# Inverting a mixture-of-experts sort for the token index alone, with the gates stored beside the gathered rows

## The diff under test

The inversion carries one value instead of five, T minus the token index, in half floats; a slot that nobody fills reads 0 and gets a padding row. VectorE makes its tables in six operations (block one-hot, token table, four groups of the row one-hot), with the pair of values innermost; ScalarE and GpSimd make none. The matmuls read the row table with a stride. The gate of every token for every expert (0 where not chosen) is made by GpSimd and stored by one DMA as eight columns behind each row of `xn2_rows`, whose rows grow from 512 to 520 floats; the first gather also waits for that store. After each gather VectorE picks the column of the block's expert by a multiply and sum, and the next gather into that buffer and the scaling on ScalarE wait for it. VectorE's loop over the blocks is written out in full.

```diff
...
     EARLY = 13
-    VALUES = 5
+    GROUP = 8
     assert S == P and FB == P // 2 and E * B == P and WCH == weights.shape[2] and WREST == rest_weights.shape[2]
-    xn2_rows = nc.dram_tensor("xn2_rows", (T + P, D), F32).ap()
+    xn2_rows = nc.dram_tensor("xn2_rows", (T + P, D + E), F32).ap()
     with ExitStack() as ctx:
         def sem(name):
...
         x1 = sb("x1", [P, B, D], F32)
         ident = sb("ident", [P, P], F32)
-        row_iota = sb("row_iota", [P, P], BF16)
+        row_pair = sb("row_pair", [P, P, 2], F16)
+        blk_pair = sb("blk_pair", [P, NBLK, 2], F16)
         blk_iota = sb("blk_iota", [P, NBLK], BF16)
         expert_iota = sb("expert_iota", [P, B, E], F32)
-        batch_off = sb("batch_off", [P, TOP_K, B], BF16)
+        token_back = sb("token_back", [P, TOP_K, B], F16)
         row_id = sb("row_id", [P, 1], F32)
-        pad_token = sb("pad_token", [P, 1], F32)
         before_expert = sb("before_expert", [P, E, E], F32)
         before_token = sb("before_token", [P, P], F16)
...
+        blk_hot = sb("blk_hot", [P, NBLK, E], F16)
...
             picked = sb("picked", [P, 2, B, E], F32, b)
             slot_f = sb("slot_f", [P, NA], F32, b)
             slot_i = sb("slot_i", [P, 3, NA], I32, b)
-            slot_hl = sb("slot_hl", [P, 2, NA], F32, b)
-            slot_blk = sb("slot_blk", [P, NA], BF16, b)
-            row_diff = sb("row_diff", [P, NA], F32, b)
-
-            begun = sb("begun", [P, NBLK, E - 1], F16, b)
+            slot16 = sb("slot16", [P, 2, NA], F16, b)
+
+            begun = sb("begun", [P, NBLK, E + 1], F16, b)
             blk_f = sb("blk_f", [P, NBLK + 2], F32, b)
-            gate = sb("gate", [P, NA], F32, b)
-            gate_rest = sb("gate_rest", [P, 2, NA], F32, b)
-            gate_part = sb("gate_part", [P, 3, NA], BF16, b)
-
-            row_off = sb("row_off", [P, NBLK], F32, b)
-            gate_low = sb("gate_low", [P, NBLK], F32, b)
-            hot_row = sb("hot_row", [P, NA, P], BF16, b)
-            hot_blk = sb("hot_blk", [P, NA, NBLK], BF16, b)
-            hot_val = sb("hot_val", [P, NA, VALUES, NBLK], BF16, b)
+            gate = sb("gate", [P, TOP_K, B], F32, b)
+            gate_terms = sb("gate_terms", [P, TOP_K, B, E], F32, b)
+            gate_rows = sb("gate_rows", [P, B, E], F32, b)
+
+            pad_row = sb("pad_row", [P, NBLK], F32, b)
+            hot_row = sb("hot_row", [P, NA // GROUP, P, GROUP], F16, b)
+            hot_blk = sb("hot_blk", [P, NBLK, NA], F16, b)
+            hot_token = sb("hot_token", [P, NBLK, NA], F16, b)
         with ExitStack() as c:
-            xg = sb("xg", [P, 2, D], F32, c)
+            xg = sb("xg", [P, 2, D + E], F32, c)
+            gate_pick = sb("gate_pick", [P, 2, E], F32, c)
             xg_hi = sb("xg_hi", [P, 2, KD, P], F32R, c)
             xg_lo = sb("xg_lo", [P, 2, KD, P], F32R, c)
             act_g = sb("act_g", [P, 2, F], F32, c)
...
             eng.wait_ge(signal, value)
             eng.sem_inc(waits_alone, 1)
-        quarters = [slice(q * NA // 4, (q + 1) * NA // 4) for q in range(4)]
-
-        def hot_times(eng, k, value, n):
-
-            return eng.tensor_tensor(hot_val[:, n, k, :], hot_blk[:, n, :],
-                                     value.unsqueeze(2).to_broadcast([P, n.stop - n.start, NBLK]), ALU.mult)
-
         @block.sync
         def _(sp):
             def batch(r, u):
...
                 if at(r, u, -1):
                     sp.wait_ge(zeros_made, 1)
-                    sp.dma_start(xn2_rows[T:T + P, :], xn2[:, 1, :]).then_inc(pads_stored, 16)
+                    sp.dma_start(xn2_rows[T:T + P, 0:D], xn2[:, 1, :]).then_inc(pads_stored, 16)
+                    sp.dma_start(xn2_rows[T:T + P, D:D + E], xn2[:, 1, 0:E]).then_inc(pads_stored, 16)
                     sp.dma_start(out[T:T + P, :], xn2[:, 1, :]).then_inc(pads_stored, 16)
                 if on(r, u, -2):
                     sp.wait_ge(xn2_done, i - 1)
-                    sp.dma_start(xn2_rows[bass.ds((i - 2) * P, P), :],
+                    sp.dma_start(xn2_rows[bass.ds((i - 2) * P, P), 0:D],
                                  xn2[:, u % 2, :]).then_inc(xn2_stored[u % 2], 16)
             over_batches(sp, batch, 4, 2)
...
             for i in range(0, B, 4):
                 sp.dma_start(out[i * P:(i + 4) * P, :].rearrange("(b p) d -> p b d", p=P),
                              x1[:, i:i + 4, :]).then_inc(x1_stored, 16)
+
+            sp.wait_ge(gate_rows_done, 1)
+            sp.dma_start(xn2_rows[0:T, D:D + E].rearrange("(b p) e -> p b e", p=P),
+                         gate_rows[:, :, :]).then_inc(gates_stored, 16)
...
             def sort_constants():
                 g.memset(ones16[:, :], 1.0).then_inc(const_made, 1)
-                g.iota(row_iota[:, :], [[1, P]], base=0, channel_multiplier=0,
+                g.iota(row_pair[:, :, :], [[1, P], [0, 2]], base=0, channel_multiplier=0,
                        allow_small_or_imprecise_dtypes=True).then_inc(const_made, 1)
                 g.iota(blk_iota[:, :], [[1, NBLK]], base=0, channel_multiplier=0,
                        allow_small_or_imprecise_dtypes=True).then_inc(const_made, 1)
-                g.iota(batch_off[:, :, :], [[0, TOP_K], [P, B]], base=-T, channel_multiplier=0,
+                g.iota(token_back[:, :, :], [[0, TOP_K], [-P, B]], base=T, channel_multiplier=-1,
                        allow_small_or_imprecise_dtypes=True).then_inc(const_made, 1)
-                g.iota(pad_token[:, :], [[0, 1]], base=T, channel_multiplier=1,
+                g.iota(blk_pair[:, :, :], [[1, NBLK], [0, 2]], base=0, channel_multiplier=0,
                        allow_small_or_imprecise_dtypes=True).then_inc(const_made, 1)
                 g.iota(order_base[:, :], [[16, (NBLK + 1) // 2], [0, 2]], base=-16, channel_multiplier=0,
                        allow_small_or_imprecise_dtypes=True).then_inc(const_made, 1)
...
             over_batches(pool, batch, 2, 3)
-            def then(ins):
-                ins.then_inc(split_step, 1)
-                split[0] += 1
-                pool.wait_ge(split_step, split[0])
-
-            split = [0]
+
             pool.wait_ge(gate_done, 1)
-            then(g.tensor_copy(gate_part[:, 0, :], gate[:, :]))
-            then(g.tensor_tensor(gate_rest[:, 0, :], gate[:, :], gate_part[:, 0, :], ALU.subtract))
-            then(g.tensor_copy(gate_part[:, 1, :], gate_rest[:, 0, :]))
-            then(g.tensor_tensor(gate_rest[:, 1, :], gate_rest[:, 0, :], gate_part[:, 1, :], ALU.subtract))
-            then(g.tensor_copy(gate_part[:, 2, :], gate_rest[:, 1, :]))
-
-            for q, n in enumerate(quarters):
-                pool.wait_ge(hot_blk_done, q // 2 + 1)
-
-                for k in (2, 3, 4) if q < 3 else (3, 4):
-                    hot = hot_times(g, k, gate_part[:, k - 2, n], n)
-                hot.then_inc(hot_val_pool, 1)
-
+            for k, hot in enumerate((hot1, hot2)):
+                g.tensor_tensor(gate_terms[:, k, :, :], hot[:, :, :],
+                                gate[:, k, :].unsqueeze(2).to_broadcast([P, B, E]),
+                                ALU.mult).then_inc(gate_terms_done, 1)
+            pool.wait_ge(gate_terms_done, 2)
+            g.tensor_tensor(gate_rows[:, :, :], gate_terms[:, 0, :, :], gate_terms[:, 1, :, :],
+                            ALU.add).then_inc(gate_rows_done, 1)
             pool.wait_ge(slot_token_done, 1)
-            pool.wait_ge(pads_stored, 32)
+            pool.wait_ge(pads_stored, 48)
             pool.wait_ge(xn2_stored[0], 16 * (B // 2))
             pool.wait_ge(xn2_stored[1], 16 * (B // 2))
+            pool.wait_ge(gates_stored, 16)
             for b in range(-3, NBLK + 2):
                 if b + 3 < NBLK:
                     if b >= -1:
                         pool.wait_ge(g_turned, b + 2)
+                        pool.wait_ge(gate_picked, b + 2)
                     g.indirect_dma_start(out=xg[:, (b + 3) % 2, :], out_offset=None, in_=xn2_rows[:, :],
                                          in_offset=bass.IndirectOffsetOnAxis(ap=slot_token[:, b + 3:b + 4], axis=0)
                                          ).then_inc(gathered[(b + 3) % 2], 16)
...
             t.matmul(ps_rank[:, 0:P], totals[:, :], before_batch.rearrange("p b e -> p (b e)"),
                      start=False, stop=True).then_inc(ranked, 1)
+            pe.wait_ge(hot_token_done, 1)
             for n in range(NA):
-                pe.wait_ge(hot_row_done, n + 1)
-                pe.wait_ge(hot_val_act, n + 1)
-                if n % (NA // 2) == 0:
-                    pe.wait_ge(hot_val_done, n // (NA // 2) + 1)
-                if n % (NA // 4) == 0:
-                    pe.wait_ge(hot_val_pool, n // (NA // 4) + 1)
-                mm = t.matmul(ps_inv[:, 0:VALUES * NBLK], hot_row[:, n, :],
-                              hot_val[:, n, :, :].rearrange("p v b -> p (v b)"),
+                if n % GROUP == 0:
+                    pe.wait_ge(hot_row_done, n // GROUP + 1)
```

(117 more changed lines are left out.)

## What the kernel has to compute

```
# x, ctx: (16, 128, 512); mask: (16, 128), True = masked; 8 experts, top 2, F = 192
def _L0_xattn_ref(hidden_states, memory_tokens, memory_mask):
    scores = einsum('bsd,bmd->bsm', hidden_states, memory_tokens) / sqrt(D)
    scores = where(memory_mask[:, None, :], scores, -1e30)
    readout = einsum('bsm,bmd->bsd', softmax(scores), memory_tokens)
    return where(any(memory_mask, -1)[:, None, None], readout, 0)

def moe_forward(x, w_gate_router, w_gate_proj, w_up_proj, w_down_proj):
    scores = einsum('bsd,ed->bse', x, w_gate_router)
    topk_scores, topk_idx = top_k(scores, 2)
    topk_probs = softmax(topk_scores)
    weights = sum(topk_probs[..., None] * one_hot(topk_idx, E), axis=-2)
    hidden = silu(einsum('bsd,efd->bsef', x, w_gate_proj)) * einsum('bsd,efd->bsef', x, w_up_proj)
    return einsum('bsef,edf,bse->bsd', hidden, w_down_proj, weights)

x = x + _L0_xattn_ref(layernorm(x), ctx_2048, mask_BxS2_bk0)
x = x + moe_forward(layernorm(x), ...)
```

## Where the time went without the edit

| what | value |
|---|---|
| time, median of 3 runs | 320.55 us (320.52 to 321.0) |
| the profiled execution, own time | 320.07 us |
| its span in the trace | 318.3 us |
| PE (TensorE) busy | 257.9 us, 81% |
| DVE (VectorE) busy | 181.5 us, 57% |
| POOL (GpSimd) busy | 174.0 us, 55% |
| ACT (ScalarE) busy | 143.0 us, 45% |
| chain that ended last | PE 57%, DVE 21%, issue 7%, DMA 5%, ACT 5%, POOL 2% |

### One profiled run, no edit

How to read it: one execution, slowest core, us unless ns; L and a number is a source line. 1 busy time by engine, 2 the same in 40 slices (tenths; PEclk the granted TensorE clock), 3 DMA queues, 4 the chain that set the end, 5 groups by cost and what they waited for, 6 DMA issues and landing times.

```text
span 318.3 us, 5949 instructions
## 1 busy us (share of the span) xinstructions
PE 257.9 (81%) x1429; PEld 203.4 (64%) x1430; DVE 181.5 (57%) x449; ACT 143.0 (45%) x352; POOL 174.0 (55%) x203
## 2 busy tenths in 40 slices
PE   0887788778878504479999999999999999999940
PEld 0755466456555401268888888888888888888820
DVE  4999999999988789923433333333333333333310
ACT  1784664565464137023444444444444434444420
POOL 6586665566465038233475565666465556656231
PEclk9999999999999655569999999999999999999985
DMA  5986776676521690043676776667667575766533
GB/s 196 376 264 233 258 229 214 227 231 210 206 103 69 234 359 1 7 128 72 122 130 106 136 132 115 124 126 132 112 119 132 108 132 123 132 110 121 68 45 54
DMA packets 24242, 47.68 MB, mean 150 GB/s; under 512 B 3040, under 2 KB 4064, under 8 KB 24224
## 3 DMA queue, kind: packets, MB, share of 16 engines
q0 software_dynamic: 8736, 20.45, 35.6%
q1 hardware_dynamic: 15488, 27.02, 24.8%
HBM read 28.33 MB, written 19.14 MB: 149 GB/s over the span
## 4 chain that ended last, share of the span: by engine, by line
PE 57%; DVE 21%; issue 7%; DMA 5%; ACT 5%; POOL 2%; POOLq 1%; SPq 1%; DVEq 0%; ACTq 0%
PE ps_gu L666 17%; PE ps_y L696 15%; PE ps_gu L672 8%; PE ps_xg L706 7%; DVE xn L895 6%; PE ps_s L559 4%; DVE hot_row L992 3%; DMA out<-y,slot_token 3%; DVE bn_b L842 3%; DVE x L823 2%; PE ps_h L648 2%; ACT xn_t L745 2%; DMA router_w<-router_t 1%; DVE xn L870 1%; ACT ctx_t L743 1%
## 5 line engine op out<-in xcount | busy, mean ns | idle before, releaser
L534 POOL DMA_INDIRECT out<-y,slot_token x39 | 61.8, 1585 | 32.6 <-SPq L407 25.0
L529 POOL DMA_INDIRECT xg<-xn_rows,slot_token x39 | 38.5, 987 | 54.6 <-PE ps_xg L706 47.3
L1048 DVE TENSOR_TENSOR xg_lo<-ps_xg,xg_hi 128x512 fp32r<-128x512 f32 x39 | 27.0, 692 | 69.9 <-ACT xg_hi L803 69.9
L666 PE MATMUL ps_gu<-w_hi,xg_hi 128*128 x156 | 59.8, 383 | 0.0
L666 PE MATMUL ps_gu<-w_lo,xg_hi 128*128 x156 | 53.0, 340 | 0.0
L795 ACT ACTIVATE y<-ps_y,gate_slot 128x512 f32<-128x512 f32 x39 | 26.8, 688 | 44.9 <-PE ps_y L696 43.6
L460 POOL TENSOR_TENSOR w_lo<-w_stage,w_hi 128x512 fp32r<-128x512 f32 (+1 forms) x32 | 41.3, 1292 | 6.5 <-ACT w_hi L726 6.2
L672 PE MATMUL ps_gu<-w_hi,xg_lo 128*128 x156 | 33.8, 339 | 0.0
L1038 DVE TENSOR_TENSOR hid<-act_g,ps_gu 128x128 f32<-128x128 f32 x39 | 11.3, 289 | 36.8 <-ACT act_g L788 36.8
L788 ACT ACTIVATE act_g<-ps_gu 128x192 f32<-128x192 f32 x39 | 12.9, 330 | 41.2 <-PE ps_gu L672 41.2
L706 PE MATMUL ps_xg<-ident,xg 128*128 128x128 f32 x156 | 26.4, 294 | 5.4 <-DMA xg<-xn_rows,slot_token 5.4
(11 more groups left out here) (149 smaller groups left out, 508.9 us busy)
## 6 DMA issues: line engine op xcount, KB each, us to landing
w_stage<-weights SPq DMA_DIRECT2D x32, 256.0 KB, 3.2
xn_rows<-xn SPq DMA_DIRECT2D x17, 256.0 KB, 2.2
x<-x SPq DMA_DIRECT2D x16, 256.0 KB, 2.9
ctx_in<-ctx SPq DMA_DIRECT2D x16, 256.0 KB, 3.2
out<-x SPq DMA_DIRECT2D x4, 1024.0 KB, 8.2
rest_stage<-rest_weights SPq DMA_DIRECT2D x16, 64.0 KB, 2.5
xg<-xn_rows,slot_token POOLq DMA_INDIRECT x39, 3.4
out<-y,slot_token POOLq DMA_INDIRECT x39, 4.8
```

What stands on the lines that cost most here:

```text
L529: g.indirect_dma_start(out=xg[:, (b + 3) % 2, :], out_offset=None, in_=xn2_rows[:, :], in_offset=bass.IndirectOffsetOnAxis(ap=slot_token[: ...
L534: g.indirect_dma_start(out=out[:, :], out_offset=bass.IndirectOffsetOnAxis(ap=slot_token[:, b - 2:b - 1], axis=0), in_=y[:, b % 2, :], in_ ...
L666: t.matmul(ps_gu[:, u % 2, 0:2 * F], xg_hi[:, u % 2, k, :], w[:, bass.ds(e * WGU + k * 2 * F, 2 * F)], start=(k == 0 and w is w_hi), stop= ...
L1048: v_.tensor_tensor(xg_lo[:, v % 2, :, :], ps_xg[:, v % 2, :, :], xg_hi[:, v % 2, :, :].bitcast(F32), ALU.subtract).then_inc(g_lo, 1)
```

## On the chip

Faster: a run takes 3.0% less time than it did.

The changed kernel takes 311.57 us (median of 4 runs, 310.62 to 312.26) against 320.77 us (4 runs, 320.52 to 324.08) for the kernel before; the ratio is 0.9695, with a 95% interval of 0.9653 to 0.9736. It is 3% faster. The time lies within the predicted range of 310.0 to 317.5 us, 2.0 us under the predicted 313.6.

A forecast was written before the change was run, and what follows sets the result against it. One chain from VectorE's tables to the first gather was taken to set the blocks' start, and TensorE to bound the blocks. The first gather issues some 7 us earlier: 320.55 - 7 = 313.6 us, range 310.0 to 317.5.

The forecast's parts named there:

- GpSimd's share was the largest part: Row one-hot before the blocks: 10.2 us go, above all the first 16 operations, 7.56 us against 2.60 beside GpSimd and ScalarE.
- Half floats in pairs go two at a time: VectorE's new tables, 6592 elements per partition: 4 us and done by 121 if so, otherwise at most 8.5 us, by 125.5.
- The gate store as the later of two conditions: Before the first gather: 2048 packets of 32 bytes behind x1's stores take 4 to 8 us, landing at 124 to 127.
- TensorE gets nothing more in the blocks: Blocks: bound by TensorE, to which the change gives nothing more there.
- the pick hides: Blocks: the gate pick is one short VectorE operation in a block in which VectorE mostly idles.
- the low clock: TensorE's low clock before the blocks should end as long after their start as in the kernel before.
- The strongest way to the other side: Tiny packets take over 14 us, or 2080-byte rows slow gathers and hold TensorE: kernel ends at 323 us; slower 0.06.

## Afterwards

### Why the prediction was right in its time, and wrong in one step

**The main cause.** The kernel is 9.2 us faster because the inversion's tables are made in 4.1 us by VectorE alone instead of 14.2 us by three engines, and every block waits for them. From the first table operation to the end of waiting for the indices (the start of slot_token) the traces show 15.61 us before and 6.02 us after. Two kernels between the old and the changed one split these 9.59 us:

| step | first table to slot_token, us | gained, us | time, us |
|---|---|---|---|
| kernel before | 15.61 | | 320.77 |
| gates out of the inversion, so no table work for GpSimd | 10.25 | 5.36 | 315.96 |
| token alone, in six unpaired operations | 8.79 | 1.46 | 314.58 |
| the same, in pairs (the changed kernel) | 6.02 | 2.77 | 311.57 |

**GpSimd's share was the largest part: right.** The prediction pointed to the first sixteen row operations, 7.56 us beside GpSimd's and ScalarE's work against 2.60 us for the second sixteen, and did not say which of the two was at fault. With GpSimd's work gone and ScalarE's kept, they took 2.60 us, and that is 4.96 of the 5.36 us of the table's second row. The old trace shows it too: ten of the sixteen start every 0.66 us, one for each operation of GpSimd, also after ScalarE was done, and the six after GpSimd's end every 0.16 us. The converse shows it as well: with only the row tables packed and the five values kept, the packed operations took 1.15 us instead of 0.60, GpSimd's went from 8.48 to 11.29 us, TensorE waited for GpSimd, and the kernel stayed at a ratio of 0.9968 (0.9930 to 1.0005). This agrees with the Trainium skill, SBUF — State Buffer, section "SBUF: two separate sides", by which a VectorE operation in a two-port mode or with two SBUF inputs and a GpSimd operation share one pair of ports as an exclusive lock, and the loser blocks for the whole instruction.

**Half floats in pairs go two at a time: right.** The prediction gave 4 us for the tables if so, and up to 8.5 us if not, and had the indices ready at 123 to 127.5 us. The tables took 4.06 us, and counted from the old kernel's first table the indices would be ready at 123.2 us, the early end. With the same operations unpaired they took 6.82 us (1.47, 0.81 and 4.54), and the kernel 314.58 us. An operation of 1024 elements takes 0.60 us in pairs and 1.13 us where the innermost step is zero. That is the rule of the Trainium skill, VectorE: DVE Perf Modes, section "What auto-detection actually checks": a two-operand operation gets the double rate if all its tensors are 16-bit with a step of one; the trace agrees.

**The gate store as the later of two conditions: wrong.** The prediction held the first gather back to about 126 us for 2048 pieces of 32 bytes behind four megabyte stores, landing at 124 to 127 us. The store was issued at 117.8 and landed 5.3 us later, at 123.1, in a profile in which the tables began 2.8 us later than before; on the old kernel's time that is about 120.3. The last packets of the big stores ended at 121.1 us, and the 2048 pieces were moved between 120.4 and 121.9 us, in 1.5 us: with landing, 1.9 us behind the big stores, where the prediction had estimated 4 to 8 us from no measured row. The gather left at 126.28 us, 0.3 us after the indices, as in the kernel before; the store had been done for 3.2 us. So the stretch to the gather shrank by 9.6 us, not by 7.

**Why the time was in range all the same.** The indices were ready at 126.0 us in the trace, which looks like the prediction's 126, but for another reason: the tables began at 119.76 and not at 117.00. That agreement is chance. Of these 2.76 us, 0.28 is the change's: GpSimd's gate products (116.4 to 117.7 us) slow two small integer operations of VectorE from 0.19 and 0.17 us to 0.40 and 0.33, and with them the stretch from the sum of the choices to the first table from 4.60 to 4.88 us. Some 1.1 us is one normalization of the first stage that took 1.64 us instead of 0.54. It was long in all four kernels with VectorE's block loop written out, the changed one among them, and short in the four others, so it may be the change's too; the old kernel with that loop alone written out took 321.25 us, a ratio of 0.9993 (0.9956 to 1.0030), which leaves room for about 1 us. Another 1.1 us lies at the end of the first stage, where the clock fell earlier and where the eight profiles differ by 2.3 us.

Single executions spread further than that: 23 of the old kernel took 318.79 to 323.62 us. The medians, 9.2 us apart, show the 9.6 us of the stretch nearly whole. The forecast gain of 7 us was 2.2 us too small, and the range reached 3.6 us below the forecast time.

**TensorE gets nothing more in the blocks, and the pick hides: right in the main, with two small terms unforeseen.** The pick (VectorE's choice of each slot's gate) takes 0.17 us, 39 times, in VectorE's idle time. But the third gather waits for the first pick, and leaves 5.8 to 5.9 us after the first in the three kernels that pick against 5.0 to 5.1 us in those that don't. In return the blocks follow each other in 4.240 to 4.247 us with the pick and in 4.273 us in all five kernels without it, 1.3 us over 38 blocks. The written-out loop alone, the wider tile and the longer rows with their store each left 4.273 us. What remains is the pick with the waits for it, alone or together with the written-out loop; by what path it makes TensorE's matmuls follow each other 0.7% closer, no run here shows. The prediction also let the low clock end as long after the start of the blocks as before; it ended 7.7 us after the first gather's issue instead of 7.2.

**The strongest way to the other side did not come about.** The prediction saw 323 us if the small pieces took over 14 us or the longer rows held TensorE. The pieces landed 5.3 us after their issue. Rows of 2080 bytes land in 3.5 us instead of 3.4, and with them but without the pick the pace of the blocks did not change.

### What to carry to other kernels

When one engine makes tables of 16-bit numbers from a broadcast operand, lay the output out so that a pair of equal numbers can be read as two adjacent elements; and look whether another engine's "help" stalls it, by comparing the mean of one instruction beside that engine's work and without it. Here giving GpSimd no part was worth 5.4 us of the stretch before the gather and the paired reading 2.8; packing the row tables while GpSimd kept its part was worth 1.4 us of the stretch, and no time that ten runs resolve. A value that isn't needed to find the rows can travel beside the rows it belongs to, if its store lands before the gather that follows, which is read from the last bytes in the traffic row of a trace that has the store, and not from a guess at the cost of small pieces.

### What the runs showed of the hardware that was not expected

GpSimd needs 1.52 us to write the row numbers twice each (128x256, an inner step of zero), where writing them once took 0.24 us (128x128). No cost of it is seen here: the first scores of the first stage came at 10.3 us, and at 10.1 to 11.1 us in the five kernels that write them once.

A few nanoseconds between the starts of two instructions go with 1.1 us. A normalization by VectorE takes 1.64 us, and GpSimd's subtraction beside it 1.27 us, in the four profiles in which VectorE starts 84 to 87 ns ahead of GpSimd; it takes 0.54 us, and the subtraction 1.57, in the four in which VectorE is 91 to 97 ns ahead. Whether one kernel changes between the two forms from run to run, one profile of each does not show.

The granted clock was at 0.5 of full speed, the lower of the two levels, through the sort and the inversion in all eight profiles, but it fell at another moment in each, from about 97 to 109 us, while TensorE thinned out at the end of the first stage with short idle times between its groups (in the kernel before it was busy 1.48 of the 3 us from 103 to 106, after 2.40 of the 3 us before that); in three of them it came back once and fell again. In the changed kernel's profile it was down for good from 103.2 us, in that of the kernel before from 106.2. At the low level four transposes took 1.1 us instead of 0.66 and eight router matmuls 1.87 instead of 1.06. The stretch from the last scores of the first stage to the sum of the choices took 15.3 to 17.6 us over the eight profiles. In the blocks of the changed kernel the clock was full again at 134 us, after 1.7 us of expert matmuls.
